# Keys before values in a gated delta-rule block: projections, norms and scalings of the next head group in another order

## The chip, the cores and the metric

The kernel runs on the 8 NeuronCores of one Trainium2 chip. Cores 2b and 2b + 1 work on batch row b of four. The metric is the device time of one execution in microseconds, that of the slowest core; lower is better. TensorE (PE in the profile) multiplies, VectorE (DVE) and ScalarE (ACT) work element by element and may read PSUM, GpSimd (POOL) works on SBUF only, SyncE (SP) issues the DMA transfers.

## What is computed

The reference is a network of four parts: a gated delta-rule attention, a mixture of experts, an attention with linear bias, and a latent attention with experts. Only the first part matters here, for `H = 16` heads of width 128, `T = 512` tokens and model width `D = 256`:

```
q, k, v = short_conv(x @ Wq), short_conv(x @ Wk), short_conv(x @ Wv)   # 4 taps over time, then silu
q = l2norm(q) * SCALE;  k = l2norm(k)
g = -exp(A_log) * softplus(x @ Wf1 @ Wf2 + dt_bias)     # one decay per group of 16 channels
beta = sigmoid(x @ Wb)
for t in tokens:                                        # S is 128 x 128 per head
    S = S * exp(g[t])
    delta = beta[t] * (v[t] - k[t] @ S)
    S = S + outer(k[t], delta)
    o[t] = q[t] @ S
y = o * silu(x @ Wg + bg)
out = (y * rsqrt(mean(y * y) + EPS) * norm_w) @ Wo
```

## The kernel before

The loop over tokens is not run token by token. `delta_block` cuts the 512 tokens into four chunks of 128 (`TPB`) and the 16 heads into four groups of 4 (`SLOTS`, `GROUPS`), so a group has 16 cells of 128 x 128. Within a chunk the recurrence becomes a triangular system. Its matrix is built by levels: at level l, blocks of 2^l tokens are paired, and keys and queries are scaled with the decay between a token and its block's edge. Levels 0 to 4 give the 32 x 32 blocks (`pairs`), level 5 (`near`) and 6 (`far`) join them to 64 and 128.

Each engine has its own instruction stream, written out by hand, and in each the group's body runs once for every group. Streams meet in semaphores only, so an engine that waits holds up everything behind it in its stream.

The stages of a group, by the names of the code:

- *Projections and short conv.* `project(n, g)` (line 950) makes unit n of group g in one of two PSUM banks (`bankP`), 128 x 512. There are 12 units (`PRE`): four of values, four of keys, four of queries, in this order before the change. For each, ScalarE's `tap` (line 756) copies with the first tap's weight, VectorE's `conv` (line 1308, three instructions at line 1304) adds the other three taps straight from the bank, and ScalarE's `silu` (line 764) ends it. The bank is free again only when `conv` is through. `p_units` (line 440) lists in which order uses take the two banks in turn: projections, transposed values (`vt`), transposed keys (`kt`) and output products (`out`).
- *Norms.* `norm(m)` (TensorE, line 1002) transposes keys (m = 0 to 3) or queries (4 to 7), `squares(m)` (ScalarE, line 808) sums their squares, and `norms(0)` and `norms(1)` (GpSimd, line 699) turn the sums into scales, `brk` and `cc` for the keys and `rq` for the queries.
- *Scaling.* For each level k SyncE loads 1 MB of decays in four transfers (`load_rows`, line 583) into `dec[k % 2]`. GpSimd multiplies the keys with it (`scale(k)`, line 680, four instructions at line 677), VectorE the queries (`scale_q(k)`, line 1363). The load of level k waits until both have done level k - 2. GpSimd's order is: level 0 and 1 at the end of the group before (group 0: at the start), `norms(0)`, levels 2 to 6, the suffix `LEVELS + 1`, the prefix `LEVELS`, `norms(1)`.
- *Pairs.* TensorE's `level(l)` multiplies scaled keys with scaled keys and queries; VectorE's `take_pairs(l)` (line 1393) masks, transposes in blocks of 32 and scales with `cc`. `take_values(b)` (line 1377) scales the transposed values of a unit with `brk`.
- *Elimination.* For l = 0 to 4, `eliminate(l, h)` (TensorE, line 1087) multiplies each half, `take_products` subtracts, ScalarE's `spread_q` lays out the next factor. Behind level l's products TensorE has `project(l, grp + 1)` for l below 4, then `near_pairs`, `diagonal` or `far_pairs`; VectorE has `conv(l - 1, grp + 1)` behind the products of level l. Then joins, key transposes and two `far` steps make the inverse `R`.
- *Scan.* Over the four chunks c: state products, `R1`, `U`, the new state `S` and the output. The units 4 to 10 of the next group are projected between them, unit 11 at the start of the next body.

The group's pre-computation of the next one is thus spread over three places, and in all three the order of units is that of `PRE`.

Of the kernel before, what the change touches and what calls it, by code (L numbers as in the profile page):

```python
# [6 lines left out]
P = 128  # L7
# [242 lines left out]
class DeltaWeights:  # L250
# [4 lines left out]
    def __init__(self, nc, ctx, w, consts):  # L255
# [8 lines left out]
        self.w_loaded = sem("a_w_loaded")  # L264
# [3 lines left out]

    def load_v(self, eng, grp):
        src = self.w["L0_attn_Wv"].rearrange("(c p) n -> p c n", p=P)  # L270
        eng.dma_start(self.W[:, 0, :, :], src[:, :, group_columns(grp)]).then_inc(self.v_loaded, 16)

    def load_kq(self, eng, grp):
        for k, nm in ((1, "Wk"), (2, "Wq")):
            src = self.w["L0_attn_" + nm].rearrange("(c p) n -> p c n", p=P)
            eng.dma_start(self.W[:, k, :, :], src[:, :, group_columns(grp)]).then_inc(self.w_loaded, 16)
# [42 lines left out]
def delta_block(nc, X, XT, beta, ident, decay_dram, w, dw, gw):  # L319
# [12 lines left out]
    NL = LEVELS + 2  # L332
    LOWER, UPPER = slice(0, HALF), slice(HALF, P)
# [3 lines left out]
    with ExitStack() as ctx:  # L337
# [4 lines left out]
        vkq = [sb(nm, [P, WIDE]) for nm in ("VT", "KT", "QT")]  # L342
        VT, KT, QT = vkq
# [5 lines left out]
        KQP = KQ[1]  # L349
# [6 lines left out]
        Ysb = sb("Ysb", [P, CELLS, NEAR])  # L356
        B5 = sb("B5", [P, CELLS, NEAR])
        BY = sb("BY", [P, CELLS, HALF])
# [15 lines left out]
        cc = sb("cc", [P, CELLS])  # L374
# [17 lines left out]
        const_loaded, w_loaded, g_loaded = gw.const_loaded, gw.w_loaded, gw.g_loaded  # L392
        v_loaded = gw.v_loaded
# [105 lines left out]

        def t_units():  # L500
            order = []
            for g in range(GROUPS):
                order += [(("norm", g, m), (squared, 2 * SLOTS * g + m + 1)) for m in range(0, 2 * SLOTS, 2)]
# [6 lines left out]
        def z_units():  # L510
# [4 lines left out]
            order = []  # L515
            for g in range(GROUPS):
                order += [(("norm", g, 1), (squared, 2 * SLOTS * g + 2))]
                if g:
                    order += [turn(g - 1, TPB - 1)]
                order += [(("norm", g, m), (squared, 2 * SLOTS * g + m + 1)) for m in range(3, 2 * SLOTS, 2)]  # L520
                order += [product(g, l, 1, 1) for l in range(SMALL)]
                order += [turn(g, c) for c in range(TPB - 1)]
# [52 lines left out]
        def norm_units(m):  # L575
            return TU if m % 2 == 0 else ZU
# [5 lines left out]
        def _(sp):  # L582
# [2201 lines left out]
```

## Time and profile before

| | us |
|---|---|
| median of 3 runs | 1060.34 |
| all runs | 1059.61, 1060.34, 4736.15 |
| the profiled execution | 1057.47 |
| its span, slowest core (core 4) | 1055.7 |
| spans of all cores | 1043.0 to 1055.7 |
| granted TensorE clock, mean of each core | 0.910 to 0.930 |

The profile shows one execution on core 4. A line of its timeline gives the start in us from the span's start, the duration of the run of like instructions, the engine, the line of the code, what was written from what, the number of instructions, and in brackets the idle time before it and who ended it. PEclk is the granted TensorE clock as a share of 2.4 GHz; it takes the values 1.0 and 0.5, and a mean lies between. The delta block runs from about 15 to 577 us; the rest of the span is the three other parts of the network, which stay as they are.

### The profile page before, as it was taken

The page shows a single profiled execution, that of the slowest core. Times are in us where ns is not written, and L with a number is a line of the kernel's source. Part 1 is how long each engine was busy: PE and PEld are TensorE (multiplying, and loading weights), DVE is VectorE, ACT ScalarE, POOL GpSimd, SP SyncE. Part 2 cuts the span into 40 slices and gives each one's busy share as a digit, 9 for nine tenths or more (in the row PEclk, how much of TensorE's full clock was granted, in tenths as well). Part 3 has the DMA queues.
Part 4 walks back from the last instruction along what each step waited for, and adds up shares of the span by engine and source line. Part 5 has one row for each costly group of instructions (what it writes and reads, how often), then busy time and mean ns, then how long its engine had stood idle before and what let it go on. Part 6 is the DMA issues. An engine that isn't in the chain of part 4 may idle for free. (4 is left out here: it accounts for less than half of the span.)

```text
span 1055.7 us, 23239 instructions; the slowest of 8 cores (1043.0 to 1055.7 us)
## 1 busy us (share of the span) xinstructions
PE 901.1 (85%) x9388; PEld 637.8 (60%) x9402; DVE 569.6 (54%) x1282; ACT 439.8 (42%) x1190; POOL 370.7 (35%) x321
## 2 busy tenths in 40 slices
PE   5664889969898598987977899959998999988998
PEld 3233766648765476656866555635555666666665
DVE  1858656687475874877623323359874333345333
ACT  2552554536445364553722311028872433333111
POOL 3558451796317873388712000076400000000000
PEclk9896978989699798998879899989999999999999
DMA  5447730176303653037100414024900050001331
GB/s 126 115 110 171 168 76 7 49 180 164 82 1 71 170 153 82 1 83 180 43 1 6 145 51 123 24 79 122 277 4 1 1 165 2 1 1 43 107 106 53
DMA packets 58010, 88.26 MB, mean 84 GB/s; under 512 B 8272, under 2 KB 27056, under 8 KB 57904
## 3 DMA queue, kind: packets, MB, share of 16 engines
q1 hardware_dynamic: 57632, 86.51, 31.4%
q8 instruction: 75, 1.23, 0.5%
q14 instruction: 31, 0.25, 0.1%
q10 hardware_dynamic: 272, 0.26, 0.1%
HBM read 82.56 MB, written 4.19 MB: 82 GB/s over the span
## 5 line engine op out<-in xcount | busy, mean ns | idle before, releaser
L677 POOL TENSOR_TENSOR KQ<-KT,dec 128x512 f32<-128x512 f32 x128 | 180.8, 1443 | 24.5 <-DMA dec<-decay 18.9
L939 PE MATMUL bankP<-XT,W 128*128 128x512 f32 x192 | 100.7, 652 | 19.9 <-DVE VT L1304 7.7
L825 ACT ACTIVATE Qd<-Rc 32x256 f32<-32x256 f32 x160 | 66.0, 412 | 62.2 <-DVE Rc L1448 60.4
L939 PE MATMUL bankQ<-KQ 128*32 128x32 f32 (+2 forms) x2944 | 55.3, 211 | 31.6 <-issue 24.3
L1807 PE MATMUL e_bank_d<-e_dn,e_hT 128*128 128x256 f32 (+1 forms) x288 | 77.1, 399 | 0.0
L939 PEld LDWEIGHTS bankQ<-KQ 128*32 128x32 f32 (+1 forms) x2944 | 49.3, 120 | 44.9 <-issue 34.0
L939 PEld LDWEIGHTS bankP<-XT,W 128*128 128x128 f32 x192 | 35.7, 206 | 59.7 <-issue 34.2
L1858 DVE TENSOR_TENSOR e_hT<-e_sg,e_bank_u 128x512 f32<-128x512 f32 (+2 forms) x54 | 27.1, 506 | 81.6 <-PE e_bank_u L1793 66.6
L718 POOL TENSOR_TENSOR yrs<-yms,mhalf 128x4 f32<-128x4 f32 x16 | 16.2, 1011 | 152.7 <-DVE yms L1325 152.7
L1846 ACT ACTIVATE e_sg<-e_bank_g 128x512 f32<-128x512 f32 (+1 forms) x36 | 17.7, 491 | 122.9 <-PE e_bank_g L1793 122.9
L1807 PEld LDWEIGHTS e_bank_d<-e_dn,e_hT 128*128 128x128 f32 (+1 forms) x288 | 50.1, 189 | 26.0 <-issue 21.5
L1374 DVE TENSOR_TENSOR KQ<-QT,dec 128x1024 f32<-128x1024 f32 x28 | 40.8, 1461 | 37.3 <-DMA dec<-decay 36.8
L2196 ACT ACTIVATE c_s<-c_s,c_nmax 128x512 f32<-128x512 f32 x64 | 45.9, 717 | 22.4 <-DVE c_nmax L2274 22.4
L2274 DVE CUSTOM_DVE_ANT_0 c_s<-c_bank_s,c_table 128x512 f32<-128x512 f32 x64 | 43.6, 686 | 7.7 <-remote 5.0
L2048 POOL TENSOR_SCALAR c_table<-c_dist,c_slopes 128x896 f32<-128x896 f32 x16 | 41.1, 2581 | 15.2 <-DVE c_nmax L2274 15.2
L2116 PE MATMUL c_bank_t<-ident,c_s 128*128 128x128 f32 x256 | 42.5, 290 | 2.4 <-ACT c_pT L2180 2.4
L2031 POOL MEMSET c_Vb<- 128x2048 f32 x1 | 1.8, 1806 | 121.3 <-POOLq L108 121.3
L1304 DVE SCALAR_TENSOR_TENSOR QT<-bankP,cw,QT 128x511 f32<-128x511 f32 (+2 forms) x48 | 35.8, 748 | 11.4 <-ACT QT L761 10.2
L2583 DVE COPY l_pT<-l_bank_t 128x512 f32<-128x512 f32 (+1 forms) x32 | 17.8, 558 | 40.6 <-PE l_bank_t L2458 40.6
L1304 DVE SCALAR_TENSOR_TENSOR KT<-bankP,cw,KT 128x511 f32<-128x511 f32 (+2 forms) x48 | 35.5, 747 | 4.6 <-ACT KT L761 3.5
L1304 DVE SCALAR_TENSOR_TENSOR VT<-bankP,cw,VT 128x511 f32<-128x511 f32 (+2 forms) x48 | 35.8, 745 | 3.4 <-ACT VT L761 2.3
L2116 PEld LDWEIGHTS c_bank_t<-ident,c_s 128*128 128x128 f32 x256 | 28.0, 143 | 15.2 <-issue 11.1
(318 smaller groups left out, 2095.4 us busy)
## 6 DMA issues: line engine op xcount, KB each, us to landing
dec<-decay SPq DMA_DIRECT2D x144, 256.0 KB
e_gu<-in_L_ffn_gate_up SPq DMA_DIRECT2D x18, 368.0 KB, 3.1
e_gu<-in_L_ffn_gate_up SPq DMA_DIRECT2D x9, 512.0 KB, 3.8
e_dn<-in_L_ffn_down SPq DMA_DIRECT2D x36, 128.0 KB, 3.5
l_W<-in_L_ffn_kv_wT SPq DMA_DIRECT2D x8, 512.0 KB, 9.6
decay<-KQ SPq DMA_DIRECT2D x9, 256.0 KB, 6.2
W<-in_L_attn_Wv SPq DMA_DIRECT2D x4, 512.0 KB, 7.5
W<-in_L_attn_Wk SPq DMA_DIRECT2D x4, 512.0 KB, 7.9
```

Source lines behind the costliest of these rows:

```text
L677: last = nc.gpsimd.tensor_tensor(out[:, v], a[:, v], b[:, v], ALU.mult)
L825: last = nc.scalar.activation(Qd[near(j), eight(h), near(j)], Rc[near(j), eight(h), :], ACT.Copy)
L939: return nc.tensor.matmul(out, lhsT, rhs, start=first, stop=last)
L1304: nc.vector.scalar_tensor_tensor(v, PU.tile(x)[:, 0:T - j], cw[:, k, SLOTS * g + b, TAPS - 1 - j:TAPS - j], v, ALU.mult, ALU.add).then_inc ...
L1374: nc.vector.tensor_tensor(up(KQ[k % 2][:, 1, :], s), up(QT[:, :], s), up(dec[:, k % 2, :], s), ALU.mult).then_inc(q_scaled, 1)
L1807: last = nc.tensor.matmul(bank_d[n % 2][:, i, :], hT[e % 2][0:q, f, t * P:(t + 1) * P], dn[j][0:q, f, :], start=(f == 0), stop=(f == FC - 1))
L1858: nc.vector.tensor_tensor(hT[e % 2][0:q, f, :], sg[f][0:q, :], bank_u[f][0:q, 0:tokens], ALU.mult).then_inc(h_ready, 1)
L2048: nc.gpsimd.tensor_scalar(table[:, h % TABLES, :], aw.dist[:, :], aw.slopes[:, h:h + 1], None, ALU.mult).then_inc(table_ready, 1)
L2116: last = nc.tensor.transpose(bank_t[u % 2][:, j * P:(j + 1) * P], s[u % R][:, j * P:(j + 1) * P], ident[:, :])
L2196: nc.scalar.activation(s[u % R][:, :], s[u % R][:, :], ACT.Exp, scale=-1.0, bias=nmax[:, u % R:u % R + 1], accum_out=sums[:, g, it, a:a + ...
L2274: nc.vector.tensor_tensor_reduce(out=s[u % R][:, :], in0=bank_s[u % SB][:, :], in1=table[:, h % TABLES, off:off + T], scale=1.0, scalar=3. ...
L2583: nc.vector.tensor_copy(pT[i][:, :], bank_t[i][:, 0:WIDTH[i]]).then_inc(t_taken, 1)
```

## The change

Units are now numbered keys 0 to 3, queries 4 to 7, values 8 to 11, with a load and a semaphore for each of the three weights. What follows from it in each stream:

- Two buffers for the keys (`KTs`) and for `cc`, since the next group's keys are made while this group's are in use. `BY` and `Ysb` lie in `LL` now, `KP` and `QP` in the halves `KQ[0]` and `KQ[1]`.
- GpSimd: `norms(0)` of the next group after the first chunk's `scale_y`; level 1 of the next group ahead of the scan; level 0 ahead of the last chunk's `scale_y`; the prefix is scaled for queries and, behind the far pairs, for keys, with `norms(1)` between.
- TensorE: the key transposes of the next group's norm around the far steps and the first chunk; `level(0)` to `level(2)` earlier in the body, between gates and query transposes; `project(0, grp + 1)` ahead of the elimination and `project(l + 1, grp + 1)` behind level l.
- ScalarE: its `tap` and `squares` follow that order.
- VectorE: `scale_q(0)` of the next group in the last chunk; pairs and scalings one behind the other; `take_values` for two units ahead of the last pairs and for two behind them. `take_values` is the same VectorE instruction in both kernels.
- In group 0 only ten units (`EARLY`) are projected ahead of the body, the last two within it.

```diff
     def load_first(self, eng):
         eng.dma_start(self.cw[:, :, :, :], self.w["L0_attn_conv"]).then_inc(self.const_loaded, 16)
+        self.load_k(eng, 0)
+        self.load_q(eng, 0)
         self.load_v(eng, 0)
-        self.load_kq(eng, 0)
...
+        def projected(n, g):
+            k, b = divmod(n, SLOTS)
+            return (KTs[g % 2], QT, VT)[k][:, b * T:(b + 1) * T]
+
+        def scaled_at(grp, k):
+            return NL * grp + (2 - k if grp and k < 2 else k + 1)
...
                     if k >= 2:
-                        sp.wait_ge(scaled, NL * grp + k - 2 + 1)
+                        sp.wait_ge(scaled, scaled_at(grp, k - 2))
                         sp.wait_ge(q_scaled, LEVELS * grp + k - 2 + 1)
...
                     elif grp:
                         sp.wait_ge(q_last, grp)
+                        sp.wait_ge(scaled, NL * grp)
...
+            def scale_q_last(grp):
+                pool.wait_ge(dec_loaded[1], loads_of(grp, LEVELS))
+                pool.wait_ge(*QU.full(("near", grp, 1)))
+                by_head(QP, QT, dec[:, 1, :]).then_inc(q_last, 1)
+
+            def scale_k_last(grp):
+                d = dec[:, 1, :]
+                pool.wait_ge(*QU.full(("far", grp, SLOTS - 1)))
+                nc.gpsimd.tensor_copy(pend[:, :], d.rearrange("p (t n) -> p t n", n=P)[:, :, P - 1])
+                by_head(KP, KTs[grp % 2], d).then_inc(scaled, 1)
...
             def body(grp, more):
-                if grp == 0:
-                    pool.wait_ge(lev_stored, 16 * LEVELS)
-                    scale(1, grp)
-                norms(0, grp)
                 for k in range(2, LEVELS):
                     scale(k, grp)
...
                 scale(LEVELS + 1, grp)
-                scale(LEVELS, grp)
+                scale_q_last(grp)
                 norms(1, grp)
+                scale_k_last(grp)
                 pool.wait_ge(norm_ready, 2 * (grp + 1))
+                if more:
+                    pool.wait_ge(silu_done, PRE * (grp + 1) + SLOTS)
+                    scale(1, grp + 1)
                 for c in range(TPB):
+                    if more and c == TPB - 1:
+                        scale(0, grp + 1)
                     scale_y(c, grp)
-                    if more and c >= TPB - 2:
-                        pool.wait_ge(silu_done, PRE * (grp + 1) + 2 * SLOTS)
-                        scale(c - (TPB - 2), grp + 1)
+                    if more and c == 0:
+                        pool.wait_ge(bv_ready, SLOTS * (grp + 1))
+                        norms(0, grp + 1)
...
+                level(3)
+                turn_values(0)
+                turn_values(1)
+                level(4)
+                turn_values(2)
+                turn_values(3)
                 if more:
-                    pe.wait_ge(v_loaded, 16 * (grp + 2))
+                    pe.wait_ge(k_loaded, 16 * (grp + 2))
+                    project(0, grp + 1)
                 for l in range(SMALL):
                     eliminate(l, 0)
                     eliminate(l, 1)
-                    if more and l < SLOTS:
-                        project(l, grp + 1)
+                    if more and l < SLOTS - 1:
+                        project(l + 1, grp + 1)
...
+                if more:
+                    norm(0, grp + 1)
                 far_a(0)
                 far_a(1)
                 far_b(0)
+                if more:
+                    norm(1, grp + 1)
                 far_b(1)
...
+                scale_q(4, grp)
+                take_pairs(3)
+                scale_q(5, grp)
                 take_values(0)
                 take_values(1)
-                take_pairs(3)
+                take_pairs(4)
                 take_values(2)
                 take_values(3)
-                scale_q(5)
-                take_pairs(4)
-                scale_q(6)
+                scale_q(6, grp)
                 for l in range(SMALL):
                     for h in range(2):
                         take_products(l, h)
...
                             conv(SLOTS + 2 * c - 1, grp + 1)
+                            if c == TPB - 1:
+                                scale_q(0, grp + 1)
```

## Rows read from the trace of the kernel before

**Rows 1.** The page, busy time (us), share and instructions of TensorE

```profile
PE 901.1 (85%) x9388; PEld 637.8 (60%) x9402; DVE 569.6 (54%) x1282; ACT 439.8 (42%) x1190; POOL 370.7 (35%) x321
```

**Rows 2.** By stretch: us, busy PE, PEld, DVE, ACT, POOL, clock, DMA share, GB/s

```profile
104.50:157.80 53.30, 44.83 (x832) 37.66 (x832) 30.61 (x70) 28.82 (x65) 26.34 (x23) 0.85 0.57 122
...
197.40:236.10 38.70, 27.32 (x725) 19.83 (x724) 29.57 (x43) 17.58 (x83) 34.84 (x27) 0.90 0.60 149
236.10:287.20 51.10, 46.41 (x832) 39.35 (x833) 30.52 (x70) 28.82 (x65) 28.06 (x24) 0.80 0.54 131
287.20:327.00 39.80, 37.81 (x197) 27.57 (x198) 25.71 (x54) 18.03 (x50) 11.69 (x13) 0.92 0.01 3
...
367.70:413.60 45.90, 41.49 (x832) 34.70 (x833) 30.54 (x70) 28.82 (x65) 28.38 (x24) 0.91 0.51 132
...
453.30:492.20 38.90, 27.16 (x726) 19.57 (x724) 29.61 (x43) 17.57 (x83) 34.66 (x27) 0.90 0.57 136
```

**Rows 3.** Timeline, GpSimd: start, us, engine, line, operation, count, idle before and releaser

```profile
74.97 0.22 POOL L710 TENSOR_TENSOR cc<-brk,rr 128x16 f32<-128x16 f32 x1
...
207.40 0.55 POOL L703 TENSOR_SCALAR ss<-sq 128x16 f32<-128x16 f32 x1 [0.66 <-ACT bankZ L814]
...
212.60 10.89 POOL L677 TENSOR_TENSOR KQ<-KT,dec 128x512 f32<-128x512 f32 x8
224.16 6.00 POOL L677 TENSOR_TENSOR KQ<-KT,dec 128x512 f32<-128x512 f32 x4 [0.67 <-DMA dec<-decay]
231.25 5.93 POOL L677 TENSOR_TENSOR KQ<-KT,dec 128x512 f32<-128x512 f32 x4 [1.09 <-DMA dec<-decay]
...
320.86 4.96 POOL L677 TENSOR_TENSOR KQ<-KT,dec 128x512 f32<-128x512 f32 x4
```

**Rows 4.** Timeline, SyncE's DMA queue: decay loads of levels 2 and 3, group 1

```profile
204.46 5.89 SPq L587 DMA_DIRECT2D dec<-decay  x8
```

**Rows 5.** Timeline, VectorE, stage A of group 1

```profile
211.33 1.23 DVE L1374 TENSOR_TENSOR KQ<-QT,dec 128x1024 f32<-128x1024 f32 x1 [3.07 <-DMA dec<-decay]
...
230.94 1.28 DVE L1381 TENSOR_TENSOR bv<-bankP,brk 128x512 f32<-128x512 f32 x2
232.14 1.47 DVE L1374 TENSOR_TENSOR KQ<-QT,dec 128x1024 f32<-128x1024 f32 x1
```

**Rows 6.** Timeline, TensorE, the elimination of group 1

```profile
236.10 2.05 PE L939 MATMUL bankY<-LL,Qd 128*128 128x128 f32 x8 [3.65 <-DVE LL L1416]
...
242.63 1.88 PE L939 MATMUL bankP<-XT,W 128*128 128x512 f32 x4
...
246.46 1.16 PE L939 MATMUL bankY<-LL,Qd 128*128 128x128 f32 x8
...
250.13 1.88 PE L939 MATMUL bankP<-XT,W 128*128 128x512 f32 x4
...
253.17 1.13 PE L939 MATMUL bankY<-LL,Qd 128*128 128x96 f32 x8
...
256.82 1.91 PE L939 MATMUL bankP<-XT,W 128*128 128x512 f32 x4
...
260.55 0.65 PE L939 MATMUL bankY<-LL,Qd 128*32 128x64 f32 x32
...
266.28 0.46 PE L939 MATMUL bankY<-LL,Qd 128*32 128x32 f32 x32
```

**Rows 7.** Timeline, VectorE, the first two convs of group 2

```profile
251.93 2.30 DVE L1304 SCALAR_TENSOR_TENSOR VT<-bankP,cw,VT 128x511 f32<-128x511 f32 x3
...
258.35 2.30 DVE L1304 SCALAR_TENSOR_TENSOR VT<-bankP,cw,VT 128x511 f32<-128x511 f32 x3
```

**Rows 8.** Timeline, TensorE: transposes before and behind an idle time

```profile
209.10 0.65 PE L1011 MATMUL bankT<-ident,QT 128*128 128x128 f32 x4
...
214.26 0.55 PE L939 MATMUL bankQ<-KQ 128*32 128x32 f32 x38 [3.60 <-issue]
214.74 1.07 PE L1011 MATMUL bankZ<-ident,QT 128*128 128x128 f32 x4
```

More of the change, by code:

```diff
@@ L373, in delta_block @@
         brk = sb("brk", [P, CELLS])
-        cc = sb("cc", [P, CELLS])
+        ccs = [sb(f"cc{j}", [P, CELLS]) for j in range(2)]
         rq = sb("rq", [P, CELLS])
@@ L502, in t_units @@
             for g in range(GROUPS):
-                order += [(("norm", g, m), (squared, 2 * SLOTS * g + m + 1)) for m in range(0, 2 * SLOTS, 2)]
+                order += [norm_of(g, m) for m in range(SLOTS, 2 * SLOTS, 2)]
                 order += [product(g, l, 1, 0) for l in range(SMALL)]
@@ L901, in body @@
                                          ACT.Copy, scale=-1.0).then_inc(r_whole, 1)
+                if more:
+                    squares(1, grp + 1)
                 for c in range(TPB):
@@ L984, in _ @@
             last.then_inc(d_b_mm, 1)
-            for n in range(2, PRE):
+            for n in range(2, EARLY):
+                if n == SLOTS:
+                    pe.wait_ge(q_loaded, 16)
+                if n == 2 * SLOTS:
+                    pe.wait_ge(v_loaded, 16)
                 project(n, 0)
@@ L989, in _, with norm @@
             pe.wait_ge(d_act, 5)
+            def norm(m, grp):
+                which, b = divmod(m, SLOTS)
+                units = norm_units(m)
+                x = ("norm", grp, m)
+                pe.wait_ge(silu_done, PRE * grp + m + 1)
+                pe.wait_ge(*units.free(x))
+                for i in range(4):
+                    t = 4 * b + i
+                    last = nc.tensor.transpose(units.tile(x)[:, i * P:(i + 1) * P],
+                                               (KTs[grp % 2], QT)[which][:, t * P:(t + 1) * P], ident[:, :])
+                last.then_inc(units.written, 1)
+            for m in range(SLOTS):
+                norm(m, 0)
             def body(grp, more):
@@ L1179, in body @@
                     y_turn(grp - 1, TPB - 1)
+                else:
+                    project(EARLY, grp)
                 gates(1, 0)
                 gates(1, 1)
[L1182 removed]
+                norm(SLOTS + 1, grp)
                 if grp:
                     y_out(grp - 1, TPB - 1)
[L1185 to L1189 removed]
+                level(2)
+                if not grp:
+                    project(EARLY + 1, grp)
+                norm(SLOTS + 2, grp)
                 for b in range(2, TPB):
@@ L1265, in body @@
                         last.then_inc(Q_written, 1)
+                    if more and c == 0:
+                        norm(3, grp + 1)
                     pe.wait_ge(*DU.free(("o", grp, c)))
@@ L1349, in _, with scale_q @@
             nc.vector.scalar_tensor_tensor(z, z, 0.0, lg, ALU.max, ALU.add).then_inc(d_a, 1)
-            for n in range(1, PRE):
+            for n in range(1, 2 * SLOTS):
                 conv(n, 0)
+            def scale_q(k, grp):
+                dve.wait_ge(dec_loaded[k % 2], loads_of(grp, k))
+                dve.wait_ge(silu_done, PRE * grp + 2 * SLOTS)
+                if k >= 2:
+                    dve.wait_ge(*QU.full(("pairs", grp, k - 2)))
+                elif grp and k:
+                    dve.wait_ge(*DU.full(("o", grp - 1, TPB - 1)))
+                elif grp:
+                    dve.wait_ge(*QU.full(("far", grp - 1, SLOTS - 1)))
+                s = 1 << k
+                nc.vector.tensor_tensor(up(KQ[k % 2][:, 1, :], s), up(QT[:, :], s), up(dec[:, k % 2, :], s),
+                                        ALU.mult).then_inc(q_scaled, 1)
+            dve.wait_ge(lev_stored, 16 * LEVELS)
+            scale_q(0, 0)
             def body(grp, more):
-                dve.wait_ge(g_loaded, 32 * (grp + 1))
+                cc = ccs[grp % 2]
                 def add_gates(b):
```

235 lines of the change are left out of this document (115 added, 120 removed).

## The prediction

> **What bounds the kernel now.** I read the page first: TensorE is busy 85% of the span [rows 1], but that share is a mean over very different stages, so it decides nothing here. The table by stretch comes next. Only the delta block is touched, four head groups, numbered from 0, of about 130 us each, and each group falls into the same three stages [rows 2]. Stage A (197.4 to 236.1) makes the scaled keys and queries of seven levels and their pairs; TensorE is busy 27.3 of 38.7 us, GpSimd 34.8. Stage B (236.1 to 287.2) eliminates; TensorE is busy 46.4 of 51.1. Stage C (287.2 to 327.0) is the scan over four chunks; TensorE 37.8 of 39.8. So A waits for others and B and C go at TensorE's pace. The third view is the timeline of each engine in group 1.
>
> In A the last wait is for GpSimd and for the decay loads that feed it. Four products of a level take about 6 us beside a busy VectorE, 4.96 alone [rows 3]; levels 2 and 3 run as one block from 212.60 to 223.49, level 4 starts at 224.16, level 5 at 231.25 behind its load. Ahead of all this stand the two levels 0 and 1 and the 5.2 us norm of the keys (207.40 to 212.60 [rows 3]), because the keys were projected after the values. A load of level 2 issued at 204.46 is used at 211.33, 6.9 us later [rows 4, 5].
>
> In B TensorE runs product, projection, product in a fixed order [rows 6], and the projections of the next group fit because the bank that each needs was emptied one level earlier by VectorE's conv [rows 7].
>
> **The change, part by part.** The words of the change name VectorE in place of ScalarE for the values; in this diff `take_values` is VectorE's on both sides, with the same four instructions, so that part only moves (two units before the last pairs, two after). It costs nothing by itself. The rest is the order.
>
> (1) Stage C and the step into A. Keys come first, so GpSimd's norm of the keys (about 5 us) moves behind the first chunk, where it has nothing to do, and level 1's scaling moves ahead of the scan. Level 0's scaling stays where it is (320.86, ends 325.8 [rows 3]) but now TensorE can use it at once. Four transposes of keys with their squares, 0.65 us each at full clock and 1.07 at half [rows 8], move into B and C. Two of them stand around the first chunk's projection, and both delay the first state copy: 1.5 us for C (bounds 0 and 2.1). VectorE's `scale_q(0)` (1.23 us, 1.47 beside GpSimd [rows 5]) goes where VectorE waits for ScalarE anyway, ahead of the chunk's last conv; without that cover it costs these 1.2 to 1.5.
> Call T the start of C. Level 0 is scaled at T + 325.8 - 287.2 + 1.5 = T + 40.1.
>
> (2) Stage A. SP's load of level 2 waits for exactly that. It landed 6.9 us behind its issue [rows 4, 5], level 5's 7.7 behind what released it; I take 7.6 here (bounds 6.9 and 7.7). Scaling of 2 ends at 13.6, of 3 at 19.6 (6 us each). Level 5's load waits for level 3's scaling and lands 7.7 us later (223.49 to 231.25 [rows 3]): 27.3. VectorE stands in order behind that load: `scale_q(5)` 1.47, two units of values 1.28, the last pairs about 2.5 (233.6 to 236.1), one more unit of values 0.64, because the next group's project(0) wants that bank, then project(0) 1.9 ahead of the first elimination [rows 5, 6]. Sum 7.8, so the elimination starts 35.1 after level 0, T + 75.2; without project(0) in the last group T + 72.7. Before it was 236.1 - 157.8 = 78.3, 367.7 - 287.2 = 80.5, 492.2 - 413.6 = 78.6 [rows 2]. Gains 3.1, 5.3 and 5.9. VectorE's own work in A, 29.6 us [rows 2], would nearly fill the new length, so much more than 8 can't come.
> Group 0: the key norm ready at 75.2 [rows 3] comes when four units of projection fewer stand ahead of it, near 69.5. Behind it VectorE still has some 29 us (three convs of 2.3, four scalings of 1.4, the rest of the first pairs and four further pairs of about 2.5, four gates and three units of values of 0.65), and project(0) 1.9: the elimination at 100.3 against 104.5, a gain of 4.2 (bounds 0 and 9). All of A and C: 18.5 us gained.
>
> (3) Stage B. This is the part that speaks against the change. project(l) at level l becomes project(l + 1) at level l, but VectorE's conv(l - 1) stays behind the products of level l. TensorE has two banks for these, so project(2) needs the bank that conv(0) empties. conv(0) ends at 251.93 + 2.30 = 254.23 [rows 7]; project(2) would now stand at 250.13, where project(1) stands [rows 6]. TensorE waits 4.1 us with the diagonal and the elimination of level 2 queued behind it, and VectorE waits for those. At level 2 conv(1) ends 7.5 us after the level's start (260.65 against 253.17), the projection stood 3.65 after it: 3.9 more. At level 3 no projection is left (5.7 us from 260.55 to 266.28 could become 3.9), but ScalarE's spreads and conv(2) fill that place; I credit 1.0. Key transposes ahead of the far steps add 1.2. Together 4.1 + 3.9 - 1.0 + 1.2 = 8.2 us in each of three groups: 24.6. The last group has no projection.
>
> (4) The clock. In the trace an idle time of 3.6 us is followed by transposes of 1.07 in place of 0.65 us [rows 8]; after one of 3.65 us the first level's four products last from 236.10 to 242.63, those of the next level 246.46 to 250.13 [rows 6], so 2.9 us lost at 1.2 GHz. The two new waits are of that length and TensorE sets the pace behind them: 2.3 us each (bounds 0 and 2.9), six of them, 13.8. Against that project(0) and value transposes now fill the wait ahead of the first elimination, whose loss of 2.9 may halve: 4.5 back over three groups. Net 9.3.
> The Trainium skill (TensorE: Matmul & The Clock Gate, "What's actually happening") says that the throttled state is the default and activity lifts it, and that the ramp costs under 1% of a typical kernel; by that figure, an estimate from the page, term (4) would stay below 10.6 us and the sum would be at most about 1077 us. By the rows alone it could reach 17.4.
>
> **Sum.** -18.5 + 24.6 + 9.3 = +15.4 us. The profiled execution took 1057.5 us (span 1055.7), the median is 1060.3; the difference of 3 us stays. Forecast 1076 us, slower by 1.5%.
>
> **Rivals.**
> *No clock loss.* The waits cost only their length, because small matmuls around them keep the clock up; B's middle ran at full clock before. 1060.3 - 18.5 + 24.6 = 1066, or 1062 with the credit of (4). For it: group 2's B took 45.9 us where group 1's took 51.1 [rows 2], so the clock falls elsewhere too. Against: each idle time above 3.5 us that I looked at has slow rows behind it. Chance 0.2.
> *Stage A gives nothing.* GpSimd and VectorE slow each other (6.00 against 4.96 us for four products [rows 3]; `scale_q` 1.47 against 1.23 [rows 5]) and the loads now come closer together, so the elimination starts no earlier. Then 18.5 falls away: 1060.3 + 33.9 = 1094; half of it gives 1085. For it: the loads at 7.7 us apart already bind. Against: the 5 us norm really leaves this queue. Chance 0.22.
> The Trainium skill (GPSIMD Engine Reference, "1. Specifications") says that GpSimd's access to SBUF is shared with VectorE instructions of two SBUF inputs, which `scale_q` is. The trace agrees by the two durations above.
> *Faster.* The bank waits are absorbed: what B loses in levels 1 and 2 it finds again before the far steps, where VectorE idled before. Then 1060.3 - 18.5 + 3.6 = 1045, 1041 with the clock credit, and 1035 where the loads land 6.1 us behind the scaling (level 4's did) in place of 7.7. It decides where B's loss per group falls under about 1 us. Against: the queue of TensorE is in order, and I find no slack between level 2 and level 4. Chance 0.1.
> The forecast itself holds 0.48, its own range 1068 to 1084.
>
> **From these to the numbers.** A difference of 2% (21 us) is about what a measurement of this kernel can tell from no change. Faster by over 2% needs the third rival with its best load times: 0.08. Slower by over 2%, above 1081.5, comes from most of the second rival and the upper end of the forecast: 0.3. Within 2%: 0.62. The range 1050 to 1095 reaches from half of the third rival to all of the second.
>
> **What would show each step.** Project(2) should have an idle time of about 4 us before it, released by VectorE's conv of a key unit, in groups 0 to 2, and project(3) the same; the last group has none, and its B should keep its length. Stage A should measure about 35 us from the end of level 0's scaling to the first elimination, with the level 5 load as the last releaser. C should be 1.5 us longer. The granted clock in the middle of B should fall below 1.0. I am wrong if project(2) goes out with no wait, if A shortens by over 8 us a group, or if the scan waits for level 1's scaling or for the norm that moved into it.

## The result, and the profile after

The changed kernel took 1068.81 us (median of 5 executions, 1067.93 to 1108.28) beside 1066.26 us for the kernel before (also 5). Some executions of either kernel fall into a slower state, in which the cores of one die show a lower granted clock; all medians here are over every execution, while the ratios and their intervals rest on the fast ones alone (for the kernel before 1059.61 and 1060.34 us). The ratio is 1.008, 95% interval 1.004 to 1.012: a small loss, and no change by the bound of 2%. The profiled execution took 1067.93 us with a span of 1066.1 us on core 7, the slowest.

The page of the kernel after answers to [rows 1]:

```profile
PE 905.6 (85%) x9402; PEld 633.2 (59%) x9402; DVE 568.9 (53%) x1282; ACT 441.2 (41%) x1190; POOL 368.7 (35%) x321
```

The work is the same to 1%, so the time moved between stages. The view by stretch of the kernel after, core 4 (the core of [rows 2]): B of group 0, C, A of group 1, B of group 1.

```profile
103.90:158.80 54.90, 43.08 (x837) 34.45 (x836) 30.30 (x70) 30.25 (x75) 24.96 (x22) 0.88 0.37 100
158.80:199.20 40.40, 35.46 (x200) 26.79 (x200) 28.95 (x56) 20.92 (x72) 21.23 (x21) 0.96 0.10 22
199.20:234.20 35.00, 28.12 (x717) 19.77 (x718) 27.19 (x42) 13.58 (x54) 26.02 (x20) 0.90 0.68 170
234.20:290.10 55.90, 44.26 (x838) 36.03 (x836) 30.20 (x70) 30.35 (x75) 26.70 (x23) 0.86 0.43 112
```

A fell from 38.7 to 35.0 us and B rose from 51.1 to 55.9 with TensorE busy 44.3 us in place of 46.4 [rows 2]. B no longer goes at TensorE's pace: TensorE now idles 11.6 us in it, where it idled 4.7.

One core has stalls of its own, so I give each stage as the mean over the eight cores of the profiled execution. "Start" is the time up to group 0's first elimination product, B0 to B3 the eliminations (first elimination product to the first product of `bv` with `R`), CA1 to CA3 the scan and the following stage A.

| us | Start | B0 | B1 | B2 | B3 | CA1 | CA2 | CA3 | last C | block ends |
|---|---|---|---|---|---|---|---|---|---|---|
| before | 102.5 | 49.8 | 48.1 | 48.2 | 40.9 | 78.6 | 79.8 | 79.2 | 42.2 | 569.3 |
| after | 102.6 | 56.3 | 57.0 | 56.5 | 38.4 | 75.3 | 75.8 | 72.2 | 42.5 | 576.6 |

Scan and stage A gained 14.3 us, the three eliminations that carry projections lost 23.7, the last one gained 2.5, and group 0's start gained nothing. That is +7.3 us. Each row is one execution, and what is not touched varies by some us: in the changed kernel and the variants below in which nothing up to that place differs, the start lies between 101.7 and 105.4 us, and where nothing of B3 differs, B3 lies between 38.4 and 42.5. So the 2.5 us of the last elimination may be chance.

**Where B loses.** Timeline of TensorE in the kernel after, core 7, group 0, levels 0 to 3 of the elimination (compare [rows 6]):

```profile
105.53 1.05 PE L989 MATMUL bankY<-LL,Qd 128*128 128x128 f32 x8
...
112.93 1.16 PE L989 MATMUL bankY<-LL,Qd 128*128 128x128 f32 x8
...
120.75 3.78 PE L989 MATMUL bankP<-XT,W 128*128 128x512 f32 x4 [3.98 <-DVE KT L1373]
124.46 1.94 PE L989 MATMUL bankQ<-QT,KT 128*32 128x32 f32 x128
126.33 1.13 PE L989 MATMUL bankY<-LL,Qd 128*128 128x96 f32 x8
...
133.86 3.78 PE L989 MATMUL bankP<-XT,W 128*128 128x512 f32 x4 [3.72 <-DVE KT L1373]
137.57 3.10 PE L989 MATMUL bankQ<-KQ 128*64 128x128 f32 x16
140.60 0.65 PE L989 MATMUL bankY<-LL,Qd 128*32 128x64 f32 x32
...
144.41 0.46 PE L989 MATMUL bankY<-LL,Qd 128*32 128x32 f32 x32
```

TensorE idles 3.98 us ahead of project(2) and 3.72 ahead of project(3), both times until VectorE's conv of a key unit ends, and each projection then takes 3.78 us in place of 1.88. On all eight cores and in groups 0 to 2 the two idle times have a median of 3.99 and 3.72 us. Level 1 lasts 13.4 us (126.33 - 112.93) where it lasted 6.7 [rows 6], level 2 14.3. Level 3 lasts 3.8 us where it lasted 5.7.

**Where A gains.** GpSimd's timeline in the kernel after, core 4, group 1 (compare [rows 3]):

```profile
193.30 5.94 POOL L698 TENSOR_TENSOR KQ<-KT,dec 128x512 f32<-128x512 f32 x4
...
207.32 11.85 POOL L698 TENSOR_TENSOR KQ<-KT,dec 128x512 f32<-128x512 f32 x8 [4.21 <-DMA dec<-decay]
221.12 11.88 POOL L698 TENSOR_TENSOR KQ<-KT,dec 128x512 f32<-128x512 f32 x8 [1.96 <-DMA dec<-decay]
```

and TensorE's and VectorE's in the same stretch:

```profile
227.16 1.94 PE L989 MATMUL bankQ<-KQ 128*32 128x32 f32 x128 [5.02 <-POOL KQ L698]
229.03 1.58 PE L1077 MATMUL bankP<-ident,VT 128*128 128x128 f32 x8
232.38 1.95 PE L989 MATMUL bankP<-XT,W 128*128 128x512 f32 x4 [1.77 <-DVE bv L1454]
234.17 1.05 PE L989 MATMUL bankY<-LL,Qd 128*128 128x128 f32 x8
```

```profile
226.30 1.89 DVE L1433 TENSOR_TENSOR KQ<-QT,dec 128x1024 f32<-128x1024 f32 x1 [1.76 <-DMA dec<-decay]
228.11 1.27 DVE L1454 TENSOR_TENSOR bv<-bankP,brk 128x512 f32<-128x512 f32 x2
```

Level 0 is scaled at 193.30 + 5.94 = 199.24, 40.4 us behind the start of C (158.8). The key norm no longer stands there, every idle time of GpSimd from 207 us on is a wait for decays, and the elimination starts 34.9 us after level 0's scaling. At the end two chains meet within 0.3 us: GpSimd scales level 4, behind its load, until about 227.1, and TensorE's products of it end at 229.10 (227.16 + 1.94); VectorE is through with the scaling behind level 5's load and with two units of values at 229.38 (228.11 + 1.27). Only then can it take the last pairs.

**Where group 0 gains nothing.** Timelines of SyncE, GpSimd and TensorE in the kernel after, core 7 (the fourth fence is GpSimd's level 4 in the kernel before, core 7):

```profile
79.41 0.39 SPq L272 DMA_DIRECT2D W<-in_L_attn_Wk  x1
79.89 21.14 SPq L606 DMA_DIRECT2D dec<-decay  x12
```

```profile
64.39 10.87 POOL L698 TENSOR_TENSOR KQ<-KT,dec 128x512 f32<-128x512 f32 x8
91.65 11.89 POOL L698 TENSOR_TENSOR KQ<-KT,dec 128x512 f32<-128x512 f32 x8 [16.39 <-DMA dec<-decay]
```

```profile
76.34 3.04 PE L989 MATMUL bankP<-XT,W 128*128 128x512 f32 x4
...
98.66 1.94 PE L989 MATMUL bankQ<-KQ 128*32 128x32 f32 x128 [12.72 <-POOL KQ L698]
```

```profile
90.44 5.98 POOL L677 TENSOR_TENSOR KQ<-KT,dec 128x512 f32<-128x512 f32 x4 [1.87 <-DMA dec<-decay]
```

SyncE waits for unit 11 (`sp.wait_ge(*PU.full(("proj", grp, PRE - 1)))`) before it reloads the key weights, and level 4's decays stand behind that wait. Before, all units of group 0 were projected ahead of the body and the wait was free. Now unit 11 of group 0 is projected late, within the body (76.34 to 79.38), SyncE goes on at 79.4, and GpSimd idles 16.4 us ahead of level 4, where it idled 1.9 before. It has levels 2 and 3 some 12 us earlier than in the kernel before, and level 4 later.

### The profile page after: what moved, and what is told of

Read it like the earlier page. It is cut to its first block and busy times, and to the rows that moved or that the text cites. A ratio compares the mean times of both kernels' runs of the same rounds, so it can differ in the third digit from the quotient of the medians.

```text
span 1066.1 us, 23292 instructions; the slowest of 8 cores (1051.8 to 1066.1 us)
## 1 busy us (share of the span) xinstructions
PE 905.6 (85%) x9402; PEld 633.2 (59%) x9402; DVE 568.9 (53%) x1282; ACT 441.2 (41%) x1190; POOL 368.7 (35%) x321
## 5 line engine op out<-in xcount | busy, mean ns | idle before, releaser
L989 PE MATMUL bankP<-XT,W 128*128 128x512 f32 x192 | 109.2, 699 | 42.5 <-DVE KT L1373 30.0
L989 PEld LDWEIGHTS bankQ<-KQ 128*32 128x32 f32 (+1 forms) x2944 | 51.5, 124 | 58.8 <-POOL KQ L698 42.0
L989 PEld LDWEIGHTS bankP<-XT,W 128*128 128x128 f32 x192 | 38.1, 219 | 81.0 <-issue 38.1
L2275 ACT ACTIVATE c_s<-c_s,c_nmax 128x512 f32<-128x512 f32 x64 | 46.0, 718 | 23.1 <-DVE c_nmax L2353 23.0
L794 ACT ACTIVATE KT<-bankP,cw 128x512 f32<-128x512 f32 x16 | 11.0, 686 | 74.7 <-PE bankP L989 74.6
L1373 DVE SCALAR_TENSOR_TENSOR VT<-bankP,cw,VT 128x511 f32<-128x511 f32 (+2 forms) x48 | 35.8, 746 | 4.2 <-ACT VT L794 3.1
L2671 DVE SCALAR_TENSOR_TENSOR HID_own<-l_bank_p,l_rinv,HID_own 128x256 f32<-128x256 f32 x32 | 14.0, 479 | 44.6 <-PE l_bank_p L2562 44.6
```

Of the source, the lines that this page charges most:

```text
L989: return nc.tensor.matmul(out, lhsT, rhs, start=first, stop=last)
L1373: nc.vector.scalar_tensor_tensor(v, PU.tile(x)[:, 0:T - j], cw[:, k, SLOTS * g + b, TAPS - 1 - j:TAPS - j], v, ALU.mult, ALU.add).then_inc ...
L2275: nc.scalar.activation(s[u % R][:, :], s[u % R][:, :], ACT.Exp, scale=-1.0, bias=nmax[:, u % R:u % R + 1], accum_out=sums[:, g, it, a:a + ...
```

## The experiments

Theory: the loss is the two bank waits of each B and the clock behind them, because each projection moved one level ahead and VectorE's conv didn't. Rivals: something else in the new order costs the time (transposes of keys in B, stage A bound by VectorE), or the clock is not tied to the waits.

The runs came in three jobs on three chips, so ratios are to the kernel before in the same job.

**1. The conv follows its level.** VectorE does conv(l) behind the products of level l, so the bank of project(l + 1) is emptied one level earlier.

```diff
-                    if more and l:
-                        conv(l - 1, grp + 1)
+                    if more and l < SLOTS:
+                        conv(l, grp + 1)
```

> The kernel after the change with one edit: VectorE does conv(l) of the next group behind the products of level l, for l = 0 to 3, where it did conv(l - 1) for l = 1 to 4. Nothing is left out. Theory (the bank wait): project(2) and project(3) find their banks free, the two idle times of 4.0 and 3.7 us ahead of them go, the clock stays up behind them, and levels 1 and 2 of groups 0 to 2 fall from 13.3 and 14.2 us to 6.7 and 7.4 us. The whole falls by 3 x 13.4 = 40 us at most, and I expect 30 to 40 us of it, some 1032 us where the kernel before takes 1060 (ratio 0.965 to 0.98). Rival (the waits only cover VectorE's and ScalarE's own chain): levels 1 and 2 stay at 10 us or more and the whole stays above 1048.

Measured: 1038.09 us, ratio 0.978 (0.973 to 0.983), as the theory has it. B0 to B2 are 45.6, 45.0 and 43.8 us, 35.4 less than in the changed kernel, and C and A stay within 1.3 us a group. The rival of the key transposes falls: they are still there. Of the 35.4, three times 3.98 + 3.72 are 23.1 us of waits. Nearly all of the other 12.3 lie in levels 1 and 2 as well (11.4 by the means over cores and groups), where the mean granted clock rose from 0.78 to 0.98; some 1.5 lie in the joins and far steps, ahead of which conv(3) no longer stands. So most of the 12.3 us were clock.

**2. The projections go back behind their level.** Everything else of the new order stays.

```diff
-                    project(0, grp + 1)
...
-                    if more and l < SLOTS - 1:
-                        project(l + 1, grp + 1)
+                    if more and l < SLOTS:
+                        project(l, grp + 1)
```

with ScalarE's taps one level later as well.

> The kernel after the change with the projections of the next group's keys put back to where they were: project(l) behind level l, none ahead of the first elimination, ScalarE's taps with them. Nothing is left out. Theory (the bank wait): the same two idle times go without touching VectorE, levels 0 to 3 of groups 0 to 2 take about 9.4, 6.7, 7.4 and 6.0 us as in the kernel before, and the elimination starts 2 to 4 us earlier in groups 0 to 2, because project(0) with its wait for a bank stands behind it. The whole comes out within 4 us of the run with the convs moved, near 1032 us. Rival (keys first costs something else in the elimination): the sum of levels 0 to 3 stays above 33 us.

Measured: ratio 0.982 (0.975 to 0.989). The median of all four executions is 1048.16 us, but the two that the ratio rests on took 1040.09 and 1043.62, some 4 us above those of experiment 1, as expected. Both waits are gone here too: levels 1 and 2 have 6.7 and 8.0 us in the median over cores and groups. The stages of the one profiled execution of each are further apart: B takes 51.6, 51.0 and 48.4 us, 5.5 more a group than in experiment 1, while C and A take 2.3 less, because project(0) is not ahead of the elimination. Levels 0 and 3 are as long as before (9.3 and 6.0 us in place of 7.4 and 4.1), and the joins take 8 to 9 in place of 5.8. There conv(3) stands at level 4 ahead of them, and the granted clock of joins and far steps is lower too (0.72, in experiment 1 0.81); which of the two counts for how much was not separated. That the projections one level ahead are worth keeping, once the conv moves with them, is likely from the stages, but not shown: the intervals of the two ratios overlap.

**3. The kernel before, with only the projections and taps one level ahead.** The reverse of 2, on the kernel before.

> The kernel before, values first, with only the shift of the projections: project(0) of the next group ahead of the elimination, project(l + 1) behind level l, taps with them, VectorE unchanged. Nothing is left out. Theory: the shift alone makes the loss, whatever unit is projected: levels 1 and 2 go to 13.3 and 14.2 us, levels 0 and 3 to 7.4 and 3.8, so some 7 us more a group in three groups, plus up to 2 us a group ahead of the elimination: 1080 to 1087 us where the kernel before takes 1060 (ratio 1.018 to 1.026). Rival (the loss comes with the keys' order, by their two buffers or their squares): under 1.005.

Measured: 1082.06 us, ratio 1.019 (1.013 to 1.024), as expected. B0 to B2 grow by 25.2 us in sum (56.4, 58.6, 56.3) and levels 1 and 2 last 12.7 and 14.0 us. The one edit makes the whole loss in B by itself.

**4. The waits filled, with small products at level 1.** The changed kernel, with the diagonal's 64 products three times over ahead of project(2), and a unit of far products four times ahead of project(3).

> The kernel after the change; ahead of the projections that wait for a bank at levels 1 and 2, TensorE repeats the diagonal's products three times and those of the first far unit four times, some 4 us of work whose results the real ones write over. Nothing is left out. Theory (half of the loss is the clock): the waits stay, in length 4 us, but are filled, the projection behind them takes 1.9 us in place of 3.8 and the products behind that run at full clock, so levels 1 and 2 fall from 13.3 and 14.2 to about 10.8 and 11.4 us, the whole by about 16 us (10 to 17) against the kernel after. Rival (the wait's length is all that counts): no change, or up to 6 us more where the repeats reach beyond the wait.

Measured: 1093.12 us, ratio 1.031 (1.025 to 1.037): a miss. Timeline of TensorE in this run, core 4, group 1:

```profile
255.71 1.30 PE L989 MATMUL bankQ<-QT,KT 128*32 128x32 f32 x129
258.45 1.28 PE L989 MATMUL bankQ<-QT,KT 128*32 128x32 f32 x128 [1.45 <-issue]
263.28 1.93 PE L989 MATMUL bankQ<-QT,KT 128*32 128x32 f32 x127 [3.54 <-issue]
...
275.41 3.71 PE L989 MATMUL bankQ<-KQ 128*64 128x128 f32 x32
279.20 1.98 PE L989 MATMUL bankP<-XT,W 128*128 128x512 f32 x4
```

The small products were no filler of 4 us: TensorE idled 1.45 and 3.54 us between them with nothing to wait for but its own issue, and level 1 grew to 20 us. At level 2 the wide ones (32 instructions of 128 columns) fitted the wait, the projection ran at full clock (1.98 us), and the level fell to 11.3 us. So this run says nothing of level 1's wait.

**5. The waits filled, with wide products.** Ahead of project(2) now four products of 128 x 512 into the diagonal's free bank; level 2 as in 4.

```diff
+                    for b in range(SLOTS):
+                        mm(QU.tile(x)[:, :], QT[:, 0:P], KTs[grp % 2][:, b * T:(b + 1) * T])
```

> The changed kernel; ahead of project(2) four extra TensorE products of 128 x 512 into the free bank of the diagonal, ahead of project(3) the far products of one unit four times over, as in the earlier run with fillers. What they write is written over by the real products; nothing is left out. At level 1 the earlier filler was 192 small products, which ran past the wait; these four take 3.7 us at full clock, as long as the wait. Theory (the two waits cost their length and the clock behind them): level 1 falls from 13.3 to about 11 us and level 2 from 14.2 to about 11.3, as it did in the earlier run; 5 us in each of three groups, 15 us of the changed kernel's 1068.8, ratio to the kernel before 0.991 to 0.997. Rival (the clock behind these waits costs nothing that a filler can give back): levels stay at 13 to 14 us, ratio 1.006 or more.

Measured: 1070.41 us, ratio 1.007 (1.004 to 1.010). Both sides were half right. The levels came out as the theory had them, 11.0 and 11.3 us in the median, yet the ratio did not fall below the changed kernel's 1.008 by more than chance; the 15 us of the theory did not come. TensorE's timeline in this run, core 5, group 0, the filler and project(2):

```profile
110.93 3.60 PE L989 MATMUL bankQ<-KT,QT 128*128 128x512 f32 x8
115.08 1.98 PE L989 MATMUL bankP<-XT,W 128*128 128x512 f32 x4 [0.56 <-DVE KT L1397]
```

View by stretch of the changed kernel, core 7, group 0, levels 1 and 2, then joins and far steps:

```profile
112.90:140.60 27.70, 19.99 (x220) 14.30 (x217) 11.95 (x27) 11.46 (x28) 14.03 (x14) 0.75 0.37 95
147.40:160.70 13.30, 10.51 (x249) 9.32 (x245) 7.75 (x15) 8.74 (x23) 2.29 (x2) 1.00 0.42 108
```

The same two stretches of the run with the filler, core 5:

```profile
107.30:129.60 22.30, 21.66 (x262) 16.38 (x263) 11.96 (x27) 10.30 (x25) 13.85 (x13) 1.00 0.35 99
136.50:154.70 18.20, 16.45 (x248) 14.70 (x248) 7.86 (x15) 8.12 (x21) 2.15 (x2) 0.61 0.49 117
```

On these two cores the granted clock in levels 1 and 2 rose from 0.75 to 1.00 and gave 5.4 us; in the joins and far steps it fell from 1.00 to 0.61 and took 4.9 back (18.2 against 13.3). TensorE had been busy 21.7 of 22.3 us in levels 1 and 2. The means over all cores and groups 0 to 2 are smaller: levels 1 and 2 gave 4.4 us a group, and joins and far steps took 2.8 back (15.3 to 18.1, granted clock 0.85 to 0.62). B0 to B2 fell by 4.5 us in sum, and a start 2.8 and a last B 4.1 us longer, neither of which has a filler, hid that in this execution. What the clock costs behind a wait is real in its place, but of what the filler gave back there, more than half was lost again in the joins.

**6. Level 4's decays of group 0 ahead of the wait for unit 11.**

```diff
-                for k in range(0 if grp else 2, SMALL - 1):
+                for k in range(0 if grp else 2, SMALL if not grp else SMALL - 1):
                     load_decay(k)
                 sp.wait_ge(*PU.full(("proj", grp, PRE - 1)))
```

(the loop behind the wait starts one level later in group 0)

> The changed kernel with one edit in group 0: SyncE's load of level 4's decays stands ahead of its wait for unit 11, which group 0 now projects late (at 76.3 us); before the edit GpSimd idles 16.4 us for these decays and TensorE 12.7 us for the scaled keys. Theory: this wait ate the gain that was forecast for group 0 (1.0 us measured where 4.2 was expected). Then the idle time before GpSimd's level 4 falls below 6 us and the first elimination of group 0 starts 3 to 4 us earlier, at about 98 us in place of 101.9; the whole kernel is 3.5 us shorter, ratio to the kernel before 1.004 to 1.006 where the changed kernel has 1.008. Rival: VectorE's own queue (convs, scalings, pairs) sets the start; then it stays within 1 us of 101.9.

Measured: 1066.51 us, ratio 1.003 (0.998 to 1.008). GpSimd's timeline, core 7:

```profile
64.39 10.95 POOL L698 TENSOR_TENSOR KQ<-KT,dec 128x512 f32<-128x512 f32 x8
82.01 11.84 POOL L698 TENSOR_TENSOR KQ<-KT,dec 128x512 f32<-128x512 f32 x8 [6.67 <-DMA dec<-decay]
```

The idle time fell from 16.4 to 6.7 us and the elimination of group 0 starts at 97.7 in place of 102.6. The three profiled executions with this edit in experiments 7 and 8 start it at 98.2 to 99.7, all those with whole loads and without it at 101.7 or later. So the place is shown. The whole time is unsettled: the stages behind it are 4.2 us longer in this execution (block end 575.9 against 576.6, B3 alone 2.8 more), and the interval holds both 1.008 and no loss.

**7. Both edits.** Experiments 1 and 6 together, twice, and experiment 1 once more beside the second.

> The changed kernel with both edits: each conv behind the products of its own level (as in the run with that edit alone, ratio 0.978), and level 4's decays of group 0 loaded ahead of the wait for unit 11. If the two act in different places they add: 0.978 less 3.5 us of 1060, ratio 0.974 to 0.976, about 1034 us. Rival: VectorE's queue sets group 0's start; then it equals the run with the first edit alone, 0.978.

> The first edit alone once more (each conv behind the products of its own level), beside the kernel with both edits on the same chip. In the earlier jobs it had 0.978 [0.973, 0.983] on one chip and both edits had 0.964 [0.957, 0.970] on another, 9.4 us apart, of which the stage tables show 4.5 in the delta block. Theory: the second edit acts in group 0 only and is worth 3 to 4 us, the rest of that distance is the chip and the chance of stalls; then this run stands 0.003 to 0.006 above the run with both edits here. Rival: both edits together shorten other stages too; then it stands 0.010 or more above it.

> Both edits once more, on the same chip as the first edit alone. Theory: 0.965 to 0.974, and 0.003 to 0.006 below the first edit alone; in group 0 the first elimination starts 2.5 to 4 us earlier than there. Rival: 0.010 or more below it, with stages behind group 0 shorter as well.

Measured: both edits 1028.70 us, ratio 0.964 (0.957 to 0.970), and 1029.38 us, 0.972 (0.968 to 0.975); the first edit again 1037.17 us, 0.980 (0.977 to 0.984). On one chip the second edit is worth 7.8 us, ratio 0.0085, between theory and rival. The stage means show both: the start falls from 105.3 to 98.2 (part of this is chance, for the first edit alone started at 101.7 in experiment 1), and B0 falls from 46.2 to 42.9. There the first edit alone has this in its trace (TensorE, core 4, group 0, level 2):

```profile
119.69 0.28 PE L989 MATMUL bankZ<-LL,Qd 128*128 128x96 f32 x1
122.04 1.02 PE L989 MATMUL bankZ<-LL,Qd 128*128 128x96 f32 x7 [2.08 <-issue]
```

Level 2 of group 0 has 9.4 us in the median over the cores with the first edit alone and 7.4 with both. Why the stall goes with the edit was not tried; in group 1 level 2 has 7.9 us with both edits, so it does not go everywhere. With both edits (the second run) the projections of levels 1 and 2 go out without a wait and at full clock (TensorE, core 7, group 0):

```profile
107.51 1.88 PE L989 MATMUL bankP<-XT,W 128*128 128x512 f32 x4
...
114.41 1.91 PE L989 MATMUL bankP<-XT,W 128*128 128x512 f32 x4
```

This version beats both kernels, by some 3% the kernel before and by 4% the changed one.

**8. Two units of values ahead of the last scaling.** Both edits, and in VectorE's stream:

```diff
-                scale_q(5, grp)
                 take_values(0)
                 take_values(1)
+                scale_q(5, grp)
```

> Both edits, and the two take_values that stand behind VectorE's scaling of level 5 moved ahead of it, so that they lie in its wait for the decays (1.8 us idle before that scaling in the changed kernel, two units take 1.28). Theory: this is VectorE's own queue at the end of stage A, the loads end last and the two units behind them count in full; then stage A falls by 1.3 us in each of four groups, 4 to 5 us, ratio 0.004 to 0.005 below both edits alone. Rival: GpSimd's scaling of level 5 and TensorE's last pairs end last, and VectorE's units lie beside them; then no change, within 0.002.

Measured: 1028.75 us, ratio 0.971 (0.967 to 0.974), beside 0.972 without it. The rival holds. By the ratio alone 4 us would not be clear of chance, but the stages CA1 to CA3 fall by 0.8 us in sum, not 3.9, and VectorE now waits for TensorE's products of level 4, which wait for GpSimd's scaling, in the time that the values took (median 0.9 us over cores and groups 1 to 3; here core 3, group 1):

```profile
210.62 0.42 DVE L1478 TENSOR_TENSOR Bc<-bankQ,mask 128x256 f32<-128x256 f32 x1 [0.90 <-PE bankQ L989]
```

**9. A quarter of each load.** Experiment 1, with a quarter of the decays of levels 2 to 6 loaded; the other columns keep old decays, so the output is not the reference's.

> Compared with the run that has each conv behind its own level's products (ratio 0.978). Of the decays of levels 2 to 6 only the first quarter of each head (128 of 512 columns) is loaded; the other columns keep old decays, so the output is not the reference's. All scalings, products and waits stay. Theory: stage A goes at the pace of the loads that wait for a scaling and land 6 to 7.7 us behind it. With loads that land in about 3 us, stage A falls by some 4 us in each of four groups or more: 12 to 20 us in all, ratio 0.959 to 0.967. Rival: VectorE's own 29.6 us of work in a stage of 35 sets the pace; then stage A falls by under 2 us a group and the ratio stays above 0.970.

Measured: 1020.51 us, ratio 0.957 (0.949 to 0.964). Against experiment 1 the stages CA1 to CA3 fall by 4.1, 4.1 and 2.7 us (72.4, 72.3, 69.2) and the start by 1.9, 12.8 us in all, the low end of the theory in the stages and somewhat more in the ratio, which was taken on another chip. The page's list of transfers for this run:

```profile
dec<-decay SPq DMA_DIRECT2D x64, 256.0 KB, 6.8
dec<-decay SPq DMA_DIRECT2D x80, 64.0 KB, 3.6
```

The last number of a line is the median time from issue to landing in us. So stage A goes at the pace of the loads that wait for a buffer, not of VectorE's own work.

## Why the prediction was right, and where it was not

The forecast was 1076 us, +15.4; the measured ratio makes +8.5 of 1060 us. The time lies in the range, 1050 to 1095, and at the lower edge of the forecast's own, 1068 to 1084. The two main terms, a gain in C and A and a larger loss in B, came with their signs and their causes. Two things did not: group 0's start, and the net of the clock with the small terms of B. They err in opposite directions (+4.3 against -10.2 us, and -2.5 in the last B), so that the sum is nearer than its parts is luck.

| | forecast | measured (stage means) |
|---|---|---|
| group 0's start | -4.2 | +0.1 |
| C and A, groups 1 to 3 | -3.1, -5.3, -5.9 | -3.3, -4.0, -7.0 |
| B with projections, three groups, waits and clock | +33.9 | +23.7 |
| last B | 0 | -2.5 |
| sum, last C included | +15.4 (1076 less 1060) | +7.3 |

**Step 1, stage C.** Level 0 of group 1 was scaled at T + 40.4 on core 4, where the prediction had T + 40.1; the medians over the cores are 40.0 to 40.2, before 38.1 to 38.4. Right.

**Step 2, stage A.** The elimination started 34.9 us behind level 0's scaling on core 4 (forecast 35.1); the means over the cores are 35.8, 35.5 and 32.1 (forecast 35.1, 35.1 and 32.6). The load of level 5 was to be the last releaser, ahead of VectorE's last queue; it was one of two, and level 4's load by way of GpSimd and TensorE ended within 0.3 us of it. The sum over groups 1 to 3, 14.3 us, is the forecast's to a tenth; single groups are off by up to 1.3 either way, so the tenth is chance. One inner number was outside its bounds: the first load came to be used 8.1 us behind the scaling (bounds 6.9 and 7.7); the later ones made up for it. Experiment 9 shows that the loads carry the stage. Experiment 8 shows the second chain: of the queue that was summed behind level 5's load, two units of values don't count by themselves.

**Step 2, group 0.** This step failed. The prediction counted VectorE's work behind the key norm and left out SyncE: a wait that cost nothing became late when the projection it waits for was moved into the body, and a load was queued behind it. The key norm did end earlier, by 8.8 us on core 7 (at 64.4 in place of 73.2), and levels 2 and 3 with it; level 4 did not. The forecast had a gain of 4.2 us there and 0.1 was lost; experiment 6, with the load ahead of that wait, gives back 4.9.

**Step 3, the two bank waits.** Forecast 4.1 and 3.9 us, measured 3.99 and 3.72, in groups 0 to 2, with the releaser named; none in the last group. Experiments 1 and 3 show them from both sides, without and alone.

**Step 3, the small terms.** These were mis-sized. Mean us of a part of B, over the cores and groups 0 to 2 ("joins" with the far steps; the forecast holds the clock terms of step 4):

| | level 0 | level 1 | level 2 | level 3 | level 4 | joins |
|---|---|---|---|---|---|---|
| before | 9.5 | 6.7 | 8.1 | 6.0 | 2.6 | 15.7 |
| after | 7.5 | 13.2 | 13.9 | 3.9 | 2.8 | 15.3 |
| change | -2.0 | +6.4 | +5.8 | -2.1 | +0.2 | -0.4 |
| forecast | -1.5 | +6.4 | +6.2 | -1.0 | 0 | +1.2 |

Level 3, with no projection left, gave 2.1 us a group where 1.0 was credited: the spreads and the conv that were thought to fill the place did not hold TensorE up. The joins were to grow by the 1.2 us of two sets of key transposes (0.60 and 0.66 us in the trace of core 7, group 0), and shrank by 0.4. These two terms are 3.3 and 4.9 of the 10.2 us by which B's loss was overrated.

**Step 4, the clock.** At the waits it is as forecast: 13.8 us expected, and 12.3 are left of experiment 1's 35.4 when the waits are taken off, most of them clock. What the step left out is that the joins run at a changing clock too, and that it rose there: the mean granted clock of joins and far steps is 0.75 before and 0.85 after. Sixteen products of 64 x 64 in the joins, in the kernel before (core 4, group 1):

```profile
277.62 1.97 PE L939 MATMUL bankY<-Tm,BY 64*64 64x64 f32 x16
```

and in the kernel after (core 7, group 0):

```profile
154.14 1.14 PE L989 MATMUL bankY<-Tm,LL 64*64 64x64 f32 x16
```

In 14 of the 24 cases (8 cores, 3 groups) the changed kernel's joins run at full clock throughout, in the kernel before in none. An estimate of the net from these rows: the two levels lost 6.4 - 4.0 and 5.8 - 3.7 us beyond their waits, 13.5 over three groups; level 0 gave 6.0 and the joins 4.8 (0.4 and the 1.2 of the transposes, three times) back. That leaves +2.7 us, where the forecast had +9.3. So the rival without a clock loss, 1066 us, comes nearer to the result than the forecast does, though the loss that it denies is in the rows: both projections last 3.78 us at 1.2 GHz in place of 1.88. It is right about the net by luck.

Where the wait itself goes (experiment 1), the mean granted clock of B rises from 0.845 to 0.925 and little is lost in the joins (0.85 to 0.81). Where the wait is filled with work (experiment 5), the loss turns up again in the joins, at 0.62. The Trainium skill (TensorE: Matmul & The Clock Gate, "What's actually happening") has the throttled state as the default that activity lifts; levels 1 and 2 of experiment 5 agree (1.00 at 21.7 of 22.3 us busy). Its joins behind them, at 0.61 with TensorE busy 16.5 of 18.2 us, don't follow from that alone, and there the measurement decides. What makes the clock fall in the joins stays open.

The rival that stage A gives nothing is refuted by the 14.3 us. The rival in which the bank waits are absorbed did not come in this kernel; experiment 1 is that case, made by hand, and at 1038 us it came near to the rival's 1041.

## What to carry to other kernels

When a producer is moved one step ahead in a ring of two buffers, move the consumer that empties the buffer as well; here the half-done move cost 23 us in waits, and the whole one turned a loss of 0.8% into a gain of 2%. Follow every wait on the moved producer in every stream, those that were free before above all, and look at what is queued behind them. Count the clock over all stages: a loss behind a wait can be offset by a gain in the next stage, and filling the wait with work may only move it, where removing the wait kept most of the gain.

## What was not expected of the hardware

- With the waits filled, the half clock moved from levels 1 and 2 to the joins (0.75 and 1.00 became 1.00 and 0.61) though TensorE idled less. The kernel before, without these waits, has its joins at 0.75 in the mean, the changed one at 0.85.
- 192 extra products of 32 columns did not run at their own pace: behind the first and the second third of them TensorE idled 1.45 and 3.54 us at issue, and the level took 20 us. Four products of 128 x 512 in that place ran 3.60 us without a gap. Which limit of the issue that is stays open.
- Stalls at issue of 2 us come and go with an edit in another engine's stream (level 2 of group 0, 9.4 and 7.4 us; what ties them together was not tried).
